# Projections and edge counting in one sequence, edge batches dealt 12, 52 and 20, and a normalisation inside the first SAGE layer

## The chip, the cores and the metric

The kernel runs on one NeuronCore of a Trainium2 chip. Its time is the device time of one launch in microseconds. Three runs of the kernel before gave 3145.24, 3153.11 and 3153.75, a median of 3153.11 us. Engines are named as the profile names them: PE is TensorE, DVE is VectorE, ACT is ScalarE, POOL is GpSimd and SP is SyncE; SP computes nothing here and issues DMAs.

## The reference, cut to what matters

The program is two layers of a graph network on 1250 nodes with 1024 features and 20000 directed edges plus 1250 self loops. The parts that the change touches are these:

```python
# layer 0
xn = _layernorm(x)
x0 = xn * rsqrt(mean(xn*xn) + EPS) * rms_w @ W_down        # GAT branch, 256 wide
xl, xr = (x0 @ Wl).reshape(n, 4, 64), (x0 @ Wr).reshape(n, 4, 64)
msg = xl[src] + xr[dst]                                    # one row per edge
e = einsum('ehd,hd->eh', where(msg > 0, msg, 0.2 * msg), att)
alpha = segment softmax of e over dst                      # then alpha-weighted sum of xl[src]
x = x + gat + linear_attention(xn) ; x = x + moe(_layernorm(x))
# layer 1
xn = _layernorm(x)
agg = segment_sum(h[src], dst); deg = segment_sum(1, dst)
h1 = relu(h @ W_self0 + (agg / max(deg, 1)) @ W_neigh0 + b0)   # SAGE layer 0 on h = xn
```

## The kernel before, in words

Nodes are taken in T = 10 tiles of R = 125 rows. The program is a row of stages ("phases"), each with one block of code for every engine and a barrier between two of them. The names of buffers carry the stage's name in the profile. In the profiled execution the stages around the change are: norm0 to about 60 us, the projections (`gat_project_phase`, proj) to 136, the counting of edges (`count_phase`) to 356, the first mixer (mix0) from 364 to 814, its output projection (out0) to 958, the attention over edges (gat), a choice of experts and the experts, then norm2 from 1626 and the first SAGE layer (sage0) from 1675.

Three pieces of work meet there.

*Projections.* Six units u of 24 matrix products each (two halves of the 256 columns by three chunks of nodes) make x0 in PSUM banks; ACT rounds (`d_hi`) and DVE makes the remainder (`d_lo`). Then ten tiles x turn x0 into rows of xl and xr, which SP stores in DRAM.

*Counting.* A matrix `at` of edge counts between all pairs of nodes is made tile by tile (c): DVE compares node numbers with edge ends and writes `hot_s` (1250 columns), ACT writes `hot_d`, PE multiplies them into `pa`, ACT copies `pa`, PE transposes it into `pt`, ACT copies that to `a_tr` and SP stores it as at[t]. ACT may overwrite `a_tr` only after the store before has landed (`s_st`). On the same queue SP issues the fills, 40 writes in two DMAs each that preset the dense score matrix.

*Edge batches.* The 21250 edges are 84 batches of 2 x 128 edges. For a batch b POOL issues four gathers (rows xl[src] and xr[dst], L521), DVE makes a step of four operations (L583 to L587, 8 scores an edge pair), and POOL issues two scatters into the dense score matrix (L528). The ring of gather buffers has RING = 6 places, POOL gathers AHEAD = 5 batches ahead, and scatters LAG = 8 batches behind at first and one behind later. `written(b)` says how many batches are scattered after turn b; it rises by two per turn for seven turns once b passes `COUNT_BATCHES`. Each scatter waits for the landing of the last one (`s_sc`). The diagonal of the score matrix, eleven small DMAs, goes ahead of the first scatter. DVE's steps stand at fixed places of its code: in count_phase after a tile's `hot_s`, in mix0 after the units named in `EDGE_AFTER` (six on each of eight column slabs of 128 columns), in out0 at the start and after numbered result tiles. `edges.gpsimd(pool, first, end)` is POOL's part in a stage: turns first to end of the loop, where turn b gathers batch b + 5.

*norm2 and sage0.* norm2 loads ten row tiles, normalises them on DVE and ACT, and PE transposes them into `layer_act_hi` and `layer_act_lo`. sage0 then splits a slab of weights in two parts (`split`, ACT then DVE), makes z = h @ W_neigh for ten tiles on PE, rounds it on ACT (`sage_z_hi`) and takes the remainder on DVE.

Of the kernel before, what the change touches and what calls it, by code (L numbers as in the profile page):

```python
# [5 lines left out]
F32 = mybir.dt.float32  # L6
# [9 lines left out]
N = 1250  # L16
# [99 lines left out]
def norm_phase(nc, name, src, act_hi, act_lo, ident, dst=None, rms=None, normalize=True, load=None, counts=None):  # L116
# [6 lines left out]
    with Phase(nc, name) as ph:  # L123
# [8 lines left out]
        pt = [ph.ps(f"pt{h}", [P, 2, BANK]) for h in range(2)]  # L132
        s_x = ph.sems("x_in", 2)
# [166 lines left out]
COUNT_BATCHES = 24  # L300
DEEP = 4
SLAB_BATCHES = 6
MIX_END = COUNT_BATCHES + SLAB_BATCHES * (D // (2 * HD))
# [14 lines left out]
class GatWeights:  # L318


    def __init__(self, ph, rms_w, w_down, wl, wr, att):
        self.sources = rms_w, w_down, wl, wr, att
        self.wd = ph.sb("wd", [P, KD, HID], F32)
# [15 lines left out]
def gat_project_phase(nc, act_hi, act_lo, rms, weights, xl, xr, loops, fill):  # L339

    with Phase(nc, "proj") as ph:
        wd, gain, wlr, attb = weights.wd, weights.gain, weights.wlr, weights.attb
        s_w, s_wlr, s_att = weights.s_w, weights.s_wlr, weights.s_att
        wd_hi, wd_lo = (ph.sb(f"wd_{s}", [P, KD, HID], F32R) for s in ("hi", "lo"))
        wlr_hi, wlr_lo = (ph.sb(f"wlr_{s}", [P, KH, 2 * HID], F32R) for s in ("hi", "lo"))
        d_hi, d_lo = (ph.sb(f"down_{s}", [P, KH, N], F32R) for s in ("hi", "lo"))  # L350
        out = ph.sb("out", [R, 2, 2, ROW], F32)
        self_ = ph.sb("self", [R, ROW], F32)
        slope = wd[:, 0:4, :].rearrange("p (k j) n -> p k (j n)", k=KH)
        lin = ph.sb("lin", [P, KH, 2 * HEADS], F32)
        lin_hi, lin_lo = (ph.sb(f"lin_{s}", [P, KH, 2 * HEADS], F32R) for s in ("hi", "lo"))
        s_link = ph.sem("link")
        bank = [ph.ps(f"bank{b}", [P, BANK]) for b in range(4)]
        plin = [ph.ps(f"plin{i}", [R, BANK]) for i in range(2)]
        s_lin, s_lhi, s_llo = ph.sem("lin"), ph.sem("lhi"), ph.sem("llo")
        s_gain = ph.sem("scaled")  # L360
        s_whi, s_wlo = ph.sem("whi"), ph.sem("wlo")
        s_mm, s_hi, s_lo = ph.sem("mm"), ph.sem("hi"), ph.sem("lo")
        s_xm, s_xo, s_st = ph.sem("xm"), ph.sem("xo"), ph.sems("st", 2)
        units = [(m, c) for m in range(KH) for c in range(len(CHUNKS))]
        with nc.Block() as block:
            @block.sync
            def _(sp):
                fill.issue(sp, 10)
                for t in range(T):
                    sp.wait_ge(s_xo, t + 1)  # L370
                    for j, x in enumerate((xl, xr)):
                        move_rows(sp, x[t * R:(t + 1) * R, :], out[:, t % 2, j, :], s_st[t % 2])
                for h in range(2):
                    sp.wait_ge(s_st[h], LANDED * T)

            @block.vector
            def _(dve):
                dve.wait_ge(s_w, 32)
                for k in range(KD):
                    dve.tensor_scalar(wd[:, k, :], wd[:, k, :], gain[:, k:k + 1], None, ALU.mult).then_inc(s_gain, 1)  # L380
                dve.wait_ge(s_whi, 1)
                dve.tensor_tensor(wd_lo[:, :, :], wd[:, :, :], wd_hi[:, :, :].bitcast(F32), ALU.subtract) \
                   .then_inc(s_wlo, 1)
                dve.wait_ge(s_whi, 2)
                dve.tensor_tensor(wlr_lo[:, :, :], wlr[:, :, :], wlr_hi[:, :, :].bitcast(F32), ALU.subtract) \
                   .then_inc(s_wlo, 1)
                dve.wait_ge(s_att, 16)
                dve.wait_ge(s_wlo, 1)
                dve.tensor_tensor(wd[:, 0:4, :],
                                  wlr[:, :, :].rearrange("p k (j n) -> p (k j) n", j=2),  # L390
                                  attb[:, :].unsqueeze(1).to_broadcast([P, 2 * KH, HID]), ALU.mult).then_inc(s_lin, 1)
                dve.wait_ge(s_lin, 1)
                dve.tensor_reduce(lin[:, :, :], slope.rearrange("p k (h d) -> p k h d", d=HD), AX.X, ALU.add) \
                   .then_inc(s_lin, 1)
                dve.wait_ge(s_lin, 2)
                dve.tensor_scalar(lin[:, :, :], lin[:, :, :], SLOPE, None, ALU.mult).then_inc(s_lin, 1)
                dve.tensor_scalar(attb[:, :], attb[:, :], 1.0 - SLOPE, None, ALU.mult).then_inc(s_lin, 1)
                dve.wait_ge(s_lhi, 1)
                dve.tensor_tensor(lin_lo[:, :, :], lin[:, :, :], lin_hi[:, :, :].bitcast(F32), ALU.subtract) \
                   .then_inc(s_llo, 1)  # L400
                dve.wait_ge(s_lin, 4)
                for u, (m, c) in enumerate(units):
                    o, n = CHUNKS[c]
                    dve.wait_ge(s_hi, u + 1)
                    dve.tensor_tensor(d_lo[:, m, o:o + n], bank[u % 4][:, 0:n], d_hi[:, m, o:o + n].bitcast(F32),
                                      ALU.subtract).then_inc(s_lo, 1)
                link = Link(dve, s_link)
                for t in range(T):
                    dve.wait_ge(s_xo, t + 1)
                    link(dve.tensor_tensor(self_[:, :], out[:, t % 2, 0, :], out[:, t % 2, 1, :], ALU.add))  # L410
                    link(dve.scalar_tensor_tensor(self_[:, 0:HID], self_[:, 0:HID], 0.0, attb[0:R, :], ALU.max, ALU.mult))
                    link(dve.tensor_reduce(loops[:, t, :], self_[:, 0:HID].rearrange("p (a d) -> p a d", a=HEADS), AX.X, ALU.add))
                    link(dve.tensor_tensor(loops[:, t, :], loops[:, t, :], self_[:, HID:], ALU.add))

            @block.scalar
            def _(act):
                act.wait_ge(s_gain, KD)
                act.activation(wd_hi[:, :, :], wd[:, :, :], ACT.Copy).then_inc(s_whi, 1)
                act.wait_ge(s_wlr, 32)
                act.activation(wlr_hi[:, :, :], wlr[:, :, :], ACT.Copy).then_inc(s_whi, 1)  # L420
                act.wait_ge(s_lin, 3)
                act.activation(lin_hi[:, :, :], lin[:, :, :], ACT.Copy).then_inc(s_lhi, 1)
                for u, (m, c) in enumerate(units):
# [14 lines left out]
            def _(pe):  # L438
                pe.wait_ge(s_wlo, 1)
                for u, (m, c) in enumerate(units):  # L440
                    o, n = CHUNKS[c]
                    if u >= 4:
                        pe.wait_ge(s_lo, u - 3)
# [2727 lines left out]
```

## Time and profile before

| what | us |
|---|---|
| median of three runs | 3153.11 |
| the profiled execution, its own time | 3166.66 |
| its span | 3165.0 |
| mean granted TensorE clock | 0.905 |
| busy: PE, DVE, ACT, POOL | 2668.0, 1632.4, 962.2, 786.2 |

The rows further down come from one profiled execution of the slowest core. In a timeline a row is start, duration, engine, line, operation, output and inputs, and in brackets how long the engine had been idle before it and what released it. "issue" means that nothing the profile shows was waited for. "POOLq" or "SPq" is the engine's own queue of instructions. In a row of windows each engine has its busy time and the number of its instructions; PEclk is the granted TensorE clock as a part of 2.4 GHz; the last two numbers are the mean busy share of the 16 DMA engines and what they moved in GB/s.

### The profile page before, as it was taken

Reading aid. Unit: us, or ns where it says so; the run is one execution under the profiler, and the core shown is the slowest. Engines: PE = TensorE matmul, PEld = TensorE weight load, DVE = VectorE, ACT = ScalarE, POOL = GpSimd, SP = SyncE. Lnnn points to the kernel's source line nnn. Section 1 sums busy time; section 2 is a strip of 40 time slices with the busy share of each in tenths; the row PEclk is TensorE's granted clock in tenths of the full one; section 3 lists DMA queues with packets and bytes.
Section 4 is the critical chain, followed back from the end, with each engine's and each line's share of the span. In section 5 each row is a group of like instructions: output and inputs, shape, how many; then the busy total and the mean of one; then the engine's idle time right before and its main releaser. Section 6 shows DMA issues by size and latency. Waiting matters only on the chain. (4 is left out here: it accounts for less than half of the span.)

```text
span 3165.0 us, 51908 instructions
## 1 busy us (share of the span) xinstructions
PE 2668.0 (84%) x19156; PEld 2512.9 (79%) x19156; DVE 1632.4 (52%) x3162; ACT 962.2 (30%) x1925; POOL 786.2 (25%) x779
## 2 busy tenths in 40 slices
PE   3877599999695984599958999899997989998278
PEld 3655599999595882588848999899997989997267
DVE  7487477777535975655553222254545232226455
ACT  4366333333103652054421000243343020011043
POOL 0277557777530320122200000000000000001254
PEclk8889799999796996599978999999998999999589
DMA  8563323333649855178644110111114661124073
GB/s 222 154 192 94 114 79 111 108 115 87 192 109 213 215 136 190 37 193 211 168 100 121 44 44 29 51 57 36 51 32 126 166 155 60 60 78 123 1 278 131
DMA packets 224457, 370.52 MB, mean 117 GB/s; under 512 B 38776, under 2 KB 166136, under 8 KB 222991
## 3 DMA queue, kind: packets, MB, share of 16 engines
q1 hardware_dynamic: 187809, 286.61, 31.6%
q0 software_dynamic: 36432, 80.98, 10.0%
q8 instruction: 142, 2.33, 0.3%
q14 instruction: 74, 0.61, 0.1%
HBM read 279.39 MB, written 99.46 MB: 120 GB/s over the span
## 5 line engine op out<-in xcount | busy, mean ns | idle before, releaser
L313 PE MATMUL mix_bank<-mix_wkv_hi,layer_act_hi 128*125 128x256 f32 x1280 | 360.3, 281 | 0.0
L314 PE MATMUL mix_bank<-mix_wkv_lo,layer_act_hi 128*125 128x256 f32 x1280 | 359.1, 281 | 0.0
L315 PE MATMUL mix_bank<-mix_wkv_hi,layer_act_lo 128*125 128x256 f32 x1280 | 359.0, 280 | 0.0
L313 PEld LDWEIGHTS mix_bank<-mix_wkv_hi,layer_act_hi 128*125 128x125 f32 x1280 | 237.5, 186 | 1.2 <-DVE mix_num L1357 1.1
L314 PEld LDWEIGHTS mix_bank<-mix_wkv_lo,layer_act_hi 128*125 128x125 f32 x1280 | 237.7, 186 | 0.3
L315 PEld LDWEIGHTS mix_bank<-mix_wkv_hi,layer_act_lo 128*125 128x125 f32 x1280 | 237.7, 186 | 0.0
L521 POOL DMA_INDIRECT edge_gl<-xl,edge_idx x168 | 174.8, 1041 | 189.9 <-POOLq L68 129.7
L528 POOL DMA_INDIRECT scores<-edge_e,edge_idx x168 | 176.2, 1049 | 146.6 <-DMA scores<-edge_e,edge_idx 106.2
L313 PE MATMUL sage_pz<-sage_wn_hi,layer_act_hi 128*125 128x256 f32 x640 | 181.9, 284 | 15.2 <-DVE sage_wn_lo L2546 15.2
L313 PE MATMUL out_bank<-out_w_hi,layer_act_hi 128*125 128x256 f32 x640 | 186.0, 291 | 9.7 <-DVE layer_act_lo L1699 7.6
L2682 PE MATMUL sage_pagg<-sage_z_hi,sage_cnt 125*125 125x256 f32 x800 | 192.8, 281 | 0.0
L2682 PE MATMUL sage_pagg<-sage_z_lo,sage_cnt 125*125 125x256 f32 x800 | 192.6, 281 | 0.0
L521 POOL DMA_INDIRECT edge_gr<-xr,edge_idx x168 | 172.7, 1028 | 51.2 <-issue 49.7
L314 PE MATMUL out_bank<-out_w_lo,layer_act_hi 128*125 128x256 f32 x640 | 182.3, 285 | 0.0
L313 PE MATMUL sage_pown<-sage_ws_hi,layer_act_hi 128*125 128x256 f32 x640 | 180.4, 282 | 2.1 <-DMA sage_cnt<-at 2.1
L315 PE MATMUL out_bank<-out_w_hi,layer_act_lo 128*125 128x256 f32 x640 | 182.1, 284 | 0.0
L314 PE MATMUL sage_pz<-sage_wn_lo,layer_act_hi 128*125 128x256 f32 x640 | 181.5, 284 | 0.0
L315 PE MATMUL sage_pz<-sage_wn_hi,layer_act_lo 128*125 128x256 f32 x640 | 181.1, 283 | 0.0
L314 PE MATMUL sage_pown<-sage_ws_lo,layer_act_hi 128*125 128x256 f32 x640 | 179.4, 280 | 0.0
L315 PE MATMUL sage_pown<-sage_ws_hi,layer_act_lo 128*125 128x256 f32 x640 | 179.3, 280 | 0.0
L840 PE MATMUL count_pa<-count_hot_s,count_hot_d 125*125 125x416 bf16 (+1 forms) x624 | 131.1, 369 | 26.9 <-DVE count_hot_s L754 24.1
L313 PE MATMUL mix_bank<-layer_act_hi,mix_wq_hi 128*128 128x416 f32 (+1 forms) x384 | 137.7, 359 | 14.5 <-DVE mix_wq_lo L1321 14.5
(522 smaller groups left out, 7472.1 us busy)
## 6 DMA issues: line engine op xcount, KB each, us to landing
ffn_raw<-in_L_ffn_w_dram SPq DMA_DIRECT2D x16, 2048.0 KB, 12.9
scores<-targets_hole SPq DMA_DIRECT2D x40, 546.9 KB
gat_sc<-scores SPq DMA_DIRECT2D x10, 2187.5 KB
block_raw<-in_L_ffn_W_dram SPq DMA_DIRECT2D x16, 1024.0 KB
mix_raw<-in_L_mix_w_qkv_dram SPq DMA_DIRECT2D x24, 512.0 KB
sage_cnt<-at SPq DMA_DIRECT2D x20, 546.9 KB
out_part<-mixt SPq DMA_DIRECT2D x16, 625.0 KB, 6.8
norm_x<-x SPq DMA_DIRECT2D x20, 448.0 KB
```

The source lines that it names most:

```text
L313: pe.matmul(out, lhs[0], rhs[0], start=first, stop=False)
L314: pe.matmul(out, lhs[0], rhs[1], start=False, stop=False)
L315: return pe.matmul(out, lhs[1], rhs[0], start=False, stop=last)
L521: pool.indirect_dma_start(buf[:, slot, j, :], None, x, self.at(row, EB * b + j)).then_inc(self.s_g[slot], 16)
L528: pool.indirect_dma_start(self.scores, self.at(2, k), self.e[:, k, :], None).then_inc(self.s_sc, 16)
L840: ins = pe.matmul(pa[:, c, 0:n], hot_d[:, j, :], hot_s[:, j, o:o + n], start=False, stop=False)
L2682: ins = pe.matmul(pagg[u % 2][:, 0:SLAB], cnt[:, t, k, :], z[s][:, k, :], start=(k, s) == (0, 0), stop=(k, s) == (T - 1, 1))
```

## The change

It has four parts.

1. *One stage for projections and counting.* `gat_project_phase` and `count_phase` become `front_phase`. PE, DVE and ACT run through one list: two units of the projection, count tile 0, four units, count tile 1, the ten row tiles, count tiles 2 to 9. The units use two PSUM banks instead of four; the small product for the attention's linear part sits at the end of the transposes' bank. DVE and ACT prepare the first group of the next count tile ahead of time. SP issues 10 fills, the row stores, 18 fills and then the stores of at[t]; the wait for the fills moves from POOL to SP at the end of the stage. POOL starts to gather only when all rows of xl and xr have landed.
2. *Batches.* Steps in the counting stage go from 24 to 12, in mix0 from 48 to 52 (one more in every second slab), in out0 from 12 to 20.
3. *POOL's ranges.* In each stage POOL's loop ends five turns earlier, so it gathers what this stage's steps take and no more. Together with the smaller count, the diagonal and the turns with two extra scatters come to lie in mix0.
4. *norm2 inside sage0.* Each row tile is normalised, transposed and then multiplied with the weights of the first slab; the second split of weights follows the ten tiles.

```diff
-COUNT_BATCHES = 24
+COUNT_BATCHES = 12
-SLAB_BATCHES = 6
-MIX_END = COUNT_BATCHES + SLAB_BATCHES * (D // (2 * HD))
+MIX_SLABS = D // (2 * HD)
+MIX_END = COUNT_BATCHES + len(EDGE_AFTER) * MIX_SLABS + MIX_SLABS // 2
...
     def diagonal(self, pool):
-        pool.wait_ge(self.fill.s_fill, self.fill.count)
...
+FRONT = [("u", 0), ("u", 1), ("c", 0)] + [("u", u) for u in range(2, KH * len(CHUNKS))] + [("c", 1)] \
+    + [("x", t) for t in range(T)] + [("c", t) for t in range(2, T)]
...
             def _(sp):
-                counts.fill.issue(sp, len(counts.fill.left))
+                fill.issue(sp, 10)
+                for t in range(T):
+                    sp.wait_ge(s_xo, t + 1)
+                    for j, x in enumerate((xl, xr)):
+                        move_rows(sp, x[t * R:(t + 1) * R, :], out[:, t % 2, j, :], s_row_st[t % 2])
+                fill.issue(sp, len(fill.left))
                 for t in range(T):
                     sp.wait_ge(s_sb, t + 1)
                     move_rows(sp, at[t], a_tr, s_st)
                 sp.wait_ge(s_st, LANDED * T)
+                sp.wait_ge(fill.s_fill, fill.count)
             @block.gpsimd
             def _(pool):
-                edges.gpsimd(pool, 0, COUNT_BATCHES)
+                for h in range(2):
+                    pool.wait_ge(s_row_st[h], LANDED * T)
+                edges.gpsimd(pool, 0, COUNT_BATCHES - AHEAD)
...
+                        with dve.Fori(1, num) as i:
+                            sources(lo, base, i)
+                        if j + 1 < T:
+                            now = spans(dve, j + 1)
+                            sources(now[0], now[2], 0)
+                        while todo.u < COUNT_BATCHES * max(0, j - 3) // (T - 4):
+                            todo.step()
...
+                def turned(t):
+                    act.wait_ge(s_at, t + 1)
+                    if t:
+                        act.wait_ge(s_st, LANDED * t)
...
-                    edges.gpsimd(pool, COUNT_BATCHES, MIX_END)
+                    edges.gpsimd(pool, COUNT_BATCHES - AHEAD, MIX_END - AHEAD)
...
+                    if todo is not None and i < len(flat) and flat[i][0] % 2 and flat[i][1] == "pair":
                         todo.step()
...
-                    edges.gpsimd(pool, MIX_END, BATCHES)
+                    edges.gpsimd(pool, MIX_END - AHEAD, BATCHES)
...
-                        if todo is not None and i in ((5, 9), (1, 4, 6, 9), (1, 4, 6, 9), (2, 5, 8))[g] and todo.left():
+                        if todo is not None and i in ((2, 5, 9), (1, 4, 6, 9), (1, 4, 6, 9), (1, 4, 6, 9))[g] and todo.left():
...
+                if new is not None:
+                    for t in range(T + 2):
+                        if t < T:
+                            new.first_half(dve, t)
+                            new.vector(dve, t)
+                        if t == 0:
+                            split(0)
+                        if 1 <= t <= T:
+                            new.remainder(dve, t - 1)
+                        if t >= 2:
+                            z_rest(t - 2)
+                    split(1)
...
-            norm_phase(nc, "norm2", xs[0], *act, ident, load=slabs[0].load)
-            sage_phase(nc, "sage0", *act, at, deg_inv, heavy, slabs[0], b0, None, hidden)
+            sage_phase(nc, "sage0", *act, at, deg_inv, heavy, slabs[0], b0, None, hidden, ident, fresh=xs[0])
```

On POOL, at the start of mix0, this stands before (edge_gl and edge_gr are the gathered rows of xl and xr, scores the score matrix):

```order
L1283 MEMSET mix_sums_f 128x256
L521 DMA edge_gl<-xl,edge_idx 128x260 [waits edge_e]
L521 DMA edge_gr<-xr,edge_idx 128x260
L528 DMA scores<-edge_e,edge_idx 1562500x4 [waits edge_sc,edge_e]
L521 DMA edge_gl<-xl,edge_idx 128x260
L521 DMA edge_gr<-xr,edge_idx 128x260
L528 DMA scores<-edge_e,edge_idx 1562500x4 [waits edge_sc]
```

And this stands there after (layer_loops holds the diagonal's scores):

```order
L1297 MEMSET mix_sums_f 128x256
L402 DMA edge_gl<-xl,edge_idx 128x260 [waits edge_e]
L402 DMA edge_gr<-xr,edge_idx 128x260
L402 DMA edge_gl<-xl,edge_idx 128x260
L402 DMA edge_gr<-xr,edge_idx 128x260
L416 DMA scores<-layer_loops 125x4 x9
L416 DMA scores<-layer_loops 124x4
L417 DMA scores<-layer_loops 4x1x1
L402 DMA edge_gl<-xl,edge_idx 128x260 [waits edge_e]
L402 DMA edge_gr<-xr,edge_idx 128x260
L409 DMA scores<-edge_e,edge_idx 1562500x4 [waits edge_sc,edge_e]
```

The gathers of the first turn are those of batch 12 instead of batch 29, no scatter has been issued yet, and the diagonal has moved here from the counting stage.

On SP, after the last row tile of the projections, this stands after the change, where the same fills and then the store of at[0] stood in a stage of their own before:

```order
L38 DMA xr<-proj_out 112x260
L38 DMA xr<-proj_out 13x260
L38 DMA scores<-targets_hole 112x5x250
L38 DMA scores<-targets_hole 13x5x250
L38 DMA scores<-targets_hole 112x5x250
```

The order of these DMAs on the queue is the old one; what has moved is the work of the other engines beside it, since count tiles 0 and 1 now stand ahead of the row tiles. On ACT, the end of count tile 2 after the change (proj_st is the landing of a store of at):

```order
L791 ACTIVATE proj_count_a_sb,proj_count_deg<-proj_count_pa 125x418 [waits proj_at,proj_a]
L791 ACTIVATE proj_count_a_sb,proj_count_deg<-proj_count_pa 125x416 x2
L750 ACTIVATE proj_count_a_tr<-proj_count_pt 125x500 [waits proj_st,proj_at]
L750 ACTIVATE proj_count_a_tr<-proj_count_pt 125x500
L750 ACTIVATE proj_count_a_tr<-proj_count_pt 125x250
```

The wait for the store of at[0] stands at the end of count tile 2 before and after; ahead of it are now the ten row tiles.

## Rows read from the trace of the kernel before

**Rows 1.** Windows by stage: counting, mix0, out0, before sage0; columns as told above.

```profile
136.00:347.00 211.00, 156.77 (x786) 110.19 (x786) 163.01 (x310) 137.29 (x402) 158.62 (x152) 0.87 0.55 154
...
364.00:814.00 450.00, 420.04 (x3072) 413.99 (x3072) 321.00 (x620) 155.27 (x393) 307.63 (x303) 0.97 0.35 102
...
814.00:958.00 144.00, 130.25 (x1034) 127.71 (x1034) 62.81 (x112) 19.14 (x24) 57.40 (x56) 0.93 0.57 156
...
1614.00:1675.00 61.00, 17.86 (x80) 16.04 (x80) 37.84 (x90) 18.50 (x31) 1.59 (x1) 0.57 0.39 109
```

**Rows 2.** Timeline of DVE: steps and hot_s in counting, steps and end of mix0.

```profile
152.27 0.69 DVE L583 TENSOR_TENSOR edge_gl<-edge_gl,edge_gr 128x520 f32<-128x520 f32 x1
...
154.53 0.69 DVE L583 TENSOR_TENSOR edge_gl<-edge_gl,edge_gr 128x520 f32<-128x520 f32 x1
...
159.42 2.76 DVE L754 TENSOR_SCALAR count_hot_s<-targets_node,targets_ends 125x1250 bf16<-125x1250 f16 x5 [2.56 <-issue]
...
333.20 0.69 DVE L583 TENSOR_TENSOR edge_gl<-edge_gl,edge_gr 128x520 f32<-128x520 f32 x1
...
375.80 0.69 DVE L583 TENSOR_TENSOR edge_gl<-edge_gl,edge_gr 128x520 f32<-128x520 f32 x1
...
778.92 0.70 DVE L583 TENSOR_TENSOR edge_gl<-edge_gl,edge_gr 128x520 f32<-128x520 f32 x1
...
797.40 1.02 DVE L1357 TENSOR_TENSOR mix_num<-mix_bank,mix_num 128x416 f32<-128x416 f32 x2
```

**Rows 3.** Windows of the gathers alone (L521), and what DVE's steps (L583) waited for.

```profile
371.00:470.00 99.00, 27.90 (x28) 0.99 0.28 83
...
470.00:627.00 157.00, 72.23 (x72) 1.00 0.37 107
...
814.00:892.00 78.00, 30.01 (x28) 0.87 0.81 226
...
  DMA edge_gr<-xr,edge_idx: 7.1, 4
```

**Rows 4.** Timeline of POOL: diagonal, stage starts, scatters, two batches without gaps.

```profile
210.73 5.59 POOL L536 DMA_DIRECT2D scores<-layer_loops  x10
...
363.62 0.20 POOL L1281 MEMSET mix_one<- 125x128 f32 x1 [7.25 <-POOLq L68]
...
427.93 1.00 POOL L528 DMA_INDIRECT scores<-edge_e,edge_idx  x1 [1.90 <-DMA scores<-edge_e,edge_idx]
...
433.24 0.97 POOL L528 DMA_INDIRECT scores<-edge_e,edge_idx  x1 [1.40 <-DMA scores<-edge_e,edge_idx]
...
792.94 0.99 POOL L528 DMA_INDIRECT scores<-edge_e,edge_idx  x1 [0.30 <-issue]
...
808.25 0.99 POOL L528 DMA_INDIRECT scores<-edge_e,edge_idx  x1 [0.30 <-issue]
...
814.15 0.53 POOL L1678 MEMSET out_nil<- 128x512 bf16 x1 [4.91 <-POOLq L68]
...
858.17 0.99 POOL L528 DMA_INDIRECT scores<-edge_e,edge_idx  x1 [4.57 <-DMA scores<-edge_e,edge_idx]
```

**Rows 5.** Timelines of SP's queue and of ACT in the counting stage.

```profile
135.33 53.36 SPq L38 DMA_DIRECT2D scores<-targets_hole  x36
...
320.81 23.73 SPq L38 DMA_DIRECT2D at<-count_a_tr  x6
...
199.34 1.34 ACT L810 ACTIVATE count_a_tr<-count_pt 125x500 f32<-125x500 f32 x3 [1.62 <-DMA at<-count_a_tr]
```

**Rows 6.** Timelines of SP, ACT and DVE: norm2 and sage0, and a norm in sage1.

```profile
1625.82 0.78 SPq L38 DMA_DIRECT2D norm_x<-x  x2
...
1709.68 0.39 ACT L2626 ACTIVATE sage_z_hi<-sage_pz 125x256 fp32r<-125x256 f32 x1 [2.45 <-PE sage_pz L315]
...
2872.91 0.81 DVE L2378 TENSOR_SCALAR sage_over<-layer_slab,sage_mv,sage_rstd 125x1024 f32<-125x1024 f32 x1
...
2878.65 0.81 DVE L2378 TENSOR_SCALAR sage_over<-layer_slab,sage_mv,sage_rstd 125x1024 f32<-125x1024 f32 x1
```

More of the change, by code:

```diff
@@ L132, in norm_phase @@
         pt = [ph.ps(f"pt{h}", [P, 2, BANK]) for h in range(2)]
+        if counts is not None:
+            counts.pm = ph.ps("pm", [P, 2, BANK])
         s_x = ph.sems("x_in", 2)
@@ L725, in count_phase @@
         s_hot, s_used, s_a, s_cp = ph.sem("hot"), ph.sem("used"), ph.sem("a"), ph.sem("cp")
         s_at, s_sb, s_st, s_link = ph.sem("at"), ph.sem("sb"), ph.sem("st"), ph.sem("link")
-        s_off, s_row = ph.sem("off"), ph.sem("row")
+        s_off, s_row, s_over, s_heavy = ph.sem("off"), ph.sem("row"), ph.sem("over"), ph.sem("heavy")
+        units = [(m, c) for m in range(KH) for c in range(len(CHUNKS))]
         with nc.Block() as block:
@@ L826, in transpose, with count @@
                     ins.then_inc(s_at, 1)
-                for t in range(T):
+                def count(t):
                     lo, num, base = spans(pe, t)
@@ L2464, in sage_phase @@
             xs = [whole_rows[:, i * D:(i + 1) * D] for i in range(2)] + [over[:, i, :] for i in range(2)]
-            norm = Normed(ph, xs, [over[:, 2 + i, :] for i in range(2)], wide_pz, dst, normed, act_hi, act_lo, ident)
+            norm = Normed(ph, xs, [over[:, 2 + i, :] for i in range(2)], wide_pz, dst, normed, act_hi, act_lo, ident,
+                          D - SLAB)
+        new = None
+        if fresh is not None:
+            new = Normed(ph, [fresh_x[:, i, :] for i in range(Normed.XS)], [fresh_y[:, i, :] for i in range(Normed.YS)],
+                         wide_late, fresh, None, act_hi, act_lo, ident, D)
         def result(u):
@@ L2485, in slab @@
                     slabs.load(sp, s)
+                if new is not None:
+                    for t in range(2):
+                        new.load(sp, t)
+                    slabs.load(sp)
+                    for t in range(2, Normed.XS):
+                        new.load(sp, t)
                 move_rows(sp, bb, bias.rearrange("(o n) -> o n", o=1).to_broadcast([R, D]), s_bias)
@@ L2491, in _ @@
                         slab(1)
+                    if new is not None and k + Normed.XS < T:
+                        new.load(sp, k + Normed.XS)
+                if new is not None:
+                    sp.wait_ge(new.s_tr, 2 * T)
                 more = is_heavy(sp)
@@ L2552, in _ @@
                 for g in range(NSLAB):
-                    for t in range(T):
+                    for t in range(T if g or new is None else 0):
                         u = T * g + t
@@ L2645, in _, with z_product @@
             def _(pe):
+                def z_product(u):
+                    if u >= 4:
+                        pe.wait_ge(s_zlo, u - 3)
+                    rows = slice(u % T * R, (u % T + 1) * R)
+                    for k in range(KD):
+                        ins = mm3(pe, pz[u % 4][:, 0:SLAB], (act_hi[:, k, rows], act_lo[:, k, rows]),
+                                  [x[:, k, :] for x in w[0]], k == 0, k == KD - 1)
+                    ins.then_inc(s_zm, 1)
+                if new is not None:
+                    for t in range(T + 1):
+                        if t < T:
+                            new.tensor(pe, t)
+                        if t == 0:
+                            pe.wait_ge(s_wlo, 1)
+                        else:
+                            pe.wait_ge(new.s_lo, 2 * t)
+                            z_product(t - 1)
                 more = is_heavy(pe)
```

409 lines of the change are left out of this document (209 added, 200 removed).

## The prediction

> **What bounds the kernel now.** I read the windows by stage first [rows 1]. In the two long stages that score the edges, TensorE is the bound: 420.04 us of 450.00 in the stage of the first mixer (mix0) and 130.25 of 144.00 in its output stage (out0). POOL, which issues the indirect DMAs of the 84 edge batches, is far from full: 307.63 and 57.40 us. In the stage that counts edges (136 to 347) no engine is full. Its pace is DVE's: between the first edge step of tile 0 (152.27) and that of tile 9 (333.20) lie 180.9 us [rows 2], 20.1 a tile, and after each tile DVE stands 2 to 3 us with issue alone, as the 2.56 us before 159.42.
>
> Then I read how POOL stands to its consumer. From 371 to 470 it issues the gathers of 7 batches, 14.1 us each; from 470 to 627 those of 18 batches, 8.72 each [rows 3]. POOL does not set that second pace, since DVE hardly waits for a gather at all (7.1 us, 4 times, over 84 steps [rows 3]). What POOL could do at best is seen at the end of mix0, where its gaps are all 0.30: from 792.94 to 808.25 two batches pass, 7.65 us each [rows 4]. So mix0 now has 8.72 us of TensorE work per batch against 7.65 of POOL work, 12% of slack, and a stock of 29 gathered batches for its start.
>
> **The change part by part.** The sum is made against the profiled execution (3166.66 us; its span is 3165.0), 13.6 above the median 3153.11.
>
> *Front.* The row tiles of the projection used to leave by 133, just ahead of the fills that start at 135.33 [rows 5]. Two count tiles now stand ahead of the last of them. A count tile without edge steps is 20.1 less 2.4 steps (24 over ten tiles) of 2.26, from 152.27 to 154.53 [rows 2], 14.7 us; so the rows end near 133 + 2 x 15 = 163. Counting tile 2 keeps ACT until about 179. ACT then needs the store of at[0], and SP issues that store behind the 18 fills that are left. Before, those 36 DMAs held SP's queue 53.36 us, from 135.33, and ACT's release on that store came at 199.34, 64 us after them [rows 5]. There it cost ACT only 1.62, since ACT was still counting tile 1 until just before. Now the fills start at 163 and the store lands at about 163 + 60 = 223, while ACT wants it at 179: 44 us in which ACT makes no hot_d, TensorE no counts and DVE soon no hot_s. After it: tile 3 to 235; tiles 4 to 9 with two edge steps each. Such a tile is 14.7 + 4.5 = 19.2, less most of the 2.56 that the prefetched first group takes away: 17.5. Six make 105, to 340. From the last tile's edge steps to the last landed store 14.6 (333.20 to 344.54 before [rows 2, 5], and 3 for the landing). That is 354.6, and 7.2 for the barrier (the 7.25 before 363.62 [rows 4]): mix0 begins at 361.8, not 363.6. **-2**, between -40 (no stall) and +10 (tiles at 19.2).
>
> The two accumulator banks instead of four, and the two extra PSUM sharings, I cost at nothing: ACT and DVE empty a bank while the 24 products of the other one run, and those are what hides it. Without that cover six units would each be late by the two copies, a few us in all, which is inside the +10.
>
> *mix0.* POOL enters it with 12 batches gathered and all but the last few stepped, where it had 29 gathered for 24 stepped. In mix0 it now has the gathers of 52 batches (12 to 63) and the diagonal, and in its turns 13 to 19 two extra scatters each, which were in the counting stage's last turns and this stage's first. TensorE wants a step every 52.3 / 6.5 = 8.0 us (six times 8.72 for a slab [rows 3], now 52 steps on 8 slabs), the first at 12 (375.80 [rows 2]). POOL's clock from mix0's start: gather 12 at 5.1, 13 at 13.8 (the ten diagonal DMAs are 5.59 [rows 4], 6.1 with the eleventh), 14 to 17 at 8.2 each: 47, ahead of DVE. Then seven turns with the extra scatters: two adjacent scatters take 5.31 (427.93 to 433.24 [rows 4]), so 7.65 + 5.31 = 13.0; the like stretch before took 14.1 [rows 3]; I take 13.4. Gather 24 is out at 141, while TensorE wants that step at 12 + 12 x 8.0 = 108: 35 us lost, and TensorE, busy 420 of 450 before, has nothing to make them up with. The other 39 at 8.2: I choose a value between 7.65 and 8.72, because the ring is now short and a part of POOL's time is waiting for a scatter to land. Gather 63 is out at 461. Then 2 to land, 2.3 for its step, 17 for what follows it (the last step began at 778.92, DVE's last operation ended at 798.4 [rows 2]), 2.5 for the store, 5 barrier: 490, against 450. **+40**. At 7.65 only the 35 stay, less the 8 by which POOL ended later than DVE before: +27. At 8.7 it is +59. DVE's waits reach TensorE because a step stands in DVE's order between two bank evacuations.
>
> *out0.* It had 7 gather batches and ended with TensorE. It now has 20. Five steps stand on DVE ahead of the last part of act_lo, without which no product can finish; their gathers used to be done when the stage began. Before, with the stage's loads in flight, the gathers of four batches went from 814.15 to 861.7 (three instructions behind the scatter at 858.17, which had waited 4.57 [rows 4]); all seven went at 11.1 each, at a DMA share of 0.81 [rows 3]. I take 47 for the first four and 8.3 for 16: the last gather is out at 179. Behind it stand 12 scatters with nothing between them, 2.66 each, 32; then 2 to land and 5 of barrier, of which the wait of 4.91 at 814.15 [rows 4] is the measure: 218 against 144. **+74**. TensorE's own way is shorter: products from about 57 (the fifth step), 127 of them, then the last step and store, about 190. At 7.65 throughout it is 153 + 29 + 7, +45; at 11.1 throughout +117.
>
> The Trainium skill (DMA: Bandwidth & Descriptors, section "Anatomy of one DMA — SWDGE (gpsimd) path") gives about 2.0 us fixed for one DMA issued from GpSimd. Adjacent scatters, each of which waits for the landing of the last, take 2.66 here [rows 4]; by the page's figure the 26 adjacent ones of the two stages would cost 52 us rather than 69, an estimate 17 us below my sum. The trace is used.
>
> *Norm and sage0.* The stage ran from the first load at 1625.82 to the last z tile at 1709.68 [rows 6]; TensorE was busy 17.86 of 61.00 us before it, at 0.57 of its clock [rows 1]. In the merged loop DVE carries the norm of a tile. The same helper's tile in sage1 takes 5.74 us (2872.91 to 2878.65 [rows 6]); there it also adds the aggregation, where the new loop has only the 0.4 of a z remainder, 0.7 less: 5.05. The split of the weights needs the slab, now issued behind two row tiles: 2 MB in all, 13 us at the 156 GB/s of out0's row [rows 1] and 2 to start, an estimate: about 1641. Nine more tiles at 5.05 give 1686.5, two trailing turns 1691; then the second split on ACT and DVE, an estimate of 4.6, which ran inside the loop before, to 1695.6, against 1709.8. **-14**, from -20 to +6.
>
> Sum: -2 + 40 + 74 - 14 = **+98**: 3265 for a profiled execution, and over the median 3153.1 + 98 = **3251**.
>
> **Rivals.** *The fills don't hold the store.* At -40 for the front instead of -2 the sum is +60: 3213. For it: ACT's 1.62 is the only wait on such a store that costs anything. Against: 64 us from the first fill to the first release, in one queue in program order. 0.15.
> *out0 stays at its contended pace.* Twenty batches at 11.1: +117 instead of +74, sum +141, 3294. For it: the 4.57 at 858.17. Against: that figure is from the 78 us in which the loads ran at a share of 0.81, the whole stage had 0.57 [rows 1, 3], and out0's loads are no more than before. 0.12.
> *Faster (the other side): the DMA engines stand emptier.* The fills and 29 batches of gathers ran side by side (DMA share 0.55 from 136 to 347 [rows 1]); now 12 batches do. If that emptiness let the store of at[0] through (-40), kept POOL at 7.65, and let adjacent scatters go at the 1.3 of every other POOL instruction (26 x 1.36 = 35 off), the sum is -40 + 27 + 45 - 14 - 35 = -17: 3136. It decides at the scatters: with the rest granted, they must be under 2.0 apart. For it: around 800 scatters that have gathers between them wait 0.30. Against: at 433.24 a scatter waits 1.40 for the last one in a stage with a DMA share of 0.35 [rows 1, 4]. 0.06, and 0.04 more for what ends within 0.3% (9 us, about what a measurement of this kernel can tell from no change).
> *The merged sage loop runs at half clock.* TensorE's short bursts between DVE's norms would then look like those of the stage before it, where the granted clock was 0.57 [rows 1], 1.2 GHz in most of it. A z tile of 2.84 us at 2.4 GHz (0.39 and 2.45 in the row of 1709.68 [rows 6]) becomes 5.7, with some 1.2 of transposes 6.9 a tile instead of 5.05: over eleven turns +20, and the sum +118, 3271. Against: in sage1 the like tiles, with more products, keep DVE's pace of 5.74. 0.05.
>
> The Trainium skill (TensorE: Matmul & The Clock Gate, section "Part 1: The HAM clock gate (the "warmup" mystery)") says that the slow clock is the default and that activity releases it. That is this rival's rule: a stage that pauses between bursts falls back. Of the norm stage the trace agrees (0.57); of such a merged loop no run here shows it yet.
>
> **How the numbers follow.** Forecast 0.58 (alone 3225 to 3280), the four rivals 0.15, 0.12, 0.06, 0.05, no change 0.04. The range of 3180 to 3300 leaves out the last case of no change, the faster one and a little at both ends of the others. Faster by over 0.3%: 0.06; within: 0.04; slower: 0.90.
>
> **What would show it.** Front: ACT idle some 40 us near 180, released by the DMA at<-count_a_tr, and mix0's first instruction near 362. mix0: DVE's idle time before edge steps goes from 7.1 us to above 40, put down to the gathers; POOL without gaps above 2 us except at scatters; stage near 490. out0: TensorE starts its products near 57 and is under 75% busy, twelve scatters stand last, stage near 218. Sage: the last z of slab 0 about 64 us after the norm's first load, not 84. I am wrong if mix0 keeps 450 us while POOL's batches stay above 8, or if ACT passes 180 without a wait.

## The result and the profile after

The changed kernel takes 3259.03 us (median of 8 runs, 3251.51 to 3271.7), the kernel before 3153.43 (8 runs, 3145.24 to 3158.01). The ratio is 1.0336 with a 95% interval of 1.0316 to 1.0356: 105.6 us slower. The forecast was 3251 us, and slower with a chance of 0.90.

Where the time went is read by the lengths of the stages. A stage begins here with POOL's first instruction in it, gat ends with the first load of the normalisation behind it, and the last column runs from norm2's first load to SP's first load for the second mixer (mix1). Lengths in us, each from one profiled execution; "early" stands for fills ahead of the rows.

| kernel | front to mix0 | mix0 | out0 | gat | norm2 and sage0 |
|---|---|---|---|---|---|
| before | 363.6 | 450.5 | 143.7 | 237.7 | 381.0 |
| changed | 346.6 | 486.4 | 228.0 | 238.6 | 369.5 |
| e3 before, norm merged | 359.4 | 448.8 | 141.6 | 232.4 | 369.6 |
| e4 before, 12/52/20 | 332.6 | 480.6 | 190.0 | 231.1 | 381.0 |
| e1 changed, lead kept | 363.6 | 481.6 | 192.2 | 231.7 | 369.8 |
| e2 changed, fills late | 310.4 | 486.0 | 227.0 | 232.5 | 369.6 |
| e9 changed, rows first | 314.2 | 486.5 | 229.0 | 232.1 | 370.6 |
| e6 early, LAG 2 | 332.5 | 456.0 | 230.1 | 232.3 | 369.8 |
| e5 24/48/12 | 418.9 | 447.1 | 143.9 | 229.1 | 369.3 |
| e7 24/48/12, early | 416.1 | 436.4 | 142.1 | 229.5 | 370.3 |
| e8 18/52/14, early | 363.0 | 443.2 | 143.4 | 230.5 | 370.4 |
| e10 24/48/12, rows first | 353.9 | 446.1 | 143.8 | 232.9 | 369.3 |
| e11 18/52/14, rows first | 334.9 | 452.5 | 148.9 | 230.4 | 369.1 |

The profiled execution of before was 13.2 above its median, and the changed one 2.5 below its own. That is why the stages of this pair add to only about 90. The profile of e3, the kernel before with one late stage changed, gives the same code in front at 359.4, 448.8 and 141.6; its first instructions on POOL in mix0, out0 and gat are these:

```profile
359.36 0.20 POOL L1281 MEMSET mix_one<- 125x128 f32 x1 [7.25 <-POOLq L68]
...
808.14 0.53 POOL L1678 MEMSET out_nil<- 128x512 bf16 x1 [4.91 <-POOLq L68]
...
949.74 0.17 POOL L941 MEMSET gat_vals<- 125x80 f32 x1 [20.95 <-POOLq L68]
```

Against these the change costs -12.8 in front, +37.6 in mix0, +86.4 in out0 and +6 in gat, and the merged norm gives 11.4 back: +106 in all, close to the 105.6 of the medians. The agreement is partly luck: nothing in gat was changed, and its 6 us are what single profiles differ by there (237.7 before and 238.6 changed, 229 to 233 in the eleven others).

Windows by stage of the changed kernel, with busy us and number of instructions of PE, PEld, DVE, ACT and POOL, then PEclk, DMA share and GB/s:

```profile
157.00:347.00 190.00, 123.00 (x644) 88.30 (x644) 112.20 (x222) 108.61 (x317) 49.01 (x51) 0.84 0.46 127
...
347.00:833.00 486.00, 429.76 (x3072) 421.58 (x3072) 330.11 (x636) 154.69 (x393) 332.81 (x336) 0.94 0.34 99
...
833.00:1061.00 228.00, 140.14 (x1034) 136.78 (x1034) 79.36 (x144) 19.21 (x24) 135.59 (x134) 0.79 0.47 129
...
1730.00:1809.00 79.00, 51.69 (x373) 48.07 (x374) 51.17 (x125) 20.52 (x43) 0.00 (x0) 0.82 0.70 178
```

They answer [rows 1]. POOL is busy about as long as before, but elsewhere: 49.01 us in front (before 158.62 in the counting stage), 332.81 in mix0 (307.63) and 135.59 in out0 (57.40). In out0 PE is busy 61% of the stage, where it was 90%. In these windows "front" begins at 157, where the rows are out, and the counting of before at 136.

The front: SP's fills, ACT's wait for the store behind them, and the first instruction of mix0.

```profile
157.24 47.62 SPq L38 DMA_DIRECT2D scores<-targets_hole  x36
...
213.60 1.34 ACT L750 ACTIVATE proj_count_a_tr<-proj_count_pt 125x500 f32<-125x500 f32 x3 [36.93 <-DMA at<-proj_count_a_tr]
...
346.60 0.21 POOL L1295 MEMSET mix_one<- 125x128 f32 x1 [52.04 <-POOLq L68]
```

The rows answer [rows 5]. The 36 DMAs are issued from 157.24 on, the store of at[0] stands behind them, and ACT has stood 36.93 us when it is released at 213.60. POOL has issued the gathers for the 12 steps of the front and has nothing left to do there; it stands 52.04 us ahead of mix0.

DVE's waits ahead of the steps, all 84, and the longest one in mix0:

```profile
  DMA edge_gr<-xr,edge_idx: 162.2, 33
...
480.14 0.70 DVE L463 TENSOR_TENSOR edge_gl<-edge_gl,edge_gr 128x520 f32<-128x520 f32 x1 [12.00 <-DMA edge_gr<-xr,edge_idx]
```

The 7.1 us of [rows 3] have become 162.2. By batch, 62 lie in mix0, most of it in steps 20 to 25, the rest in out0.

POOL's timeline: the diagonal in mix0, out0's start, and its end.

```profile
352.03 5.32 POOL L416 DMA_DIRECT2D scores<-layer_loops  x10
...
833.02 0.53 POOL L1694 MEMSET out_nil<- 128x512 bf16 x1 [19.10 <-POOLq L68]
...
1019.96 0.95 POOL L402 DMA_INDIRECT edge_gr<-xr,edge_idx  x1 [0.30 <-issue]
...
1021.21 0.99 POOL L409 DMA_INDIRECT scores<-edge_e,edge_idx  x1 [0.30 <-issue]
...
1053.02 0.97 POOL L409 DMA_INDIRECT scores<-edge_e,edge_idx  x1 [1.41 <-DMA scores<-edge_e,edge_idx]
...
1060.97 0.17 POOL L956 MEMSET gat_vals<- 125x80 f32 x1 [6.99 <-POOLq L68]
```

The last gather of out0 is issued at 1019.96, 187 us after the stage began. Thirteen scatters follow, 1021.21 to 1053.02, twelve intervals of 2.4 to 3.0 us, 2.65 in the mean, and gat begins at 1060.97.

The merged norm, SP's first load, DVE's normalisation of two tiles that are six apart, and ACT's last z tile:

```profile
1730.44 0.78 SPq L38 DMA_DIRECT2D sage_fresh_x<-x  x2
...
1757.09 0.81 DVE L2395 TENSOR_SCALAR sage_fresh_y<-sage_fresh_x,sage_mv,sage_rstd 125x1024 f32<-125x1024 f32 x1
...
1787.29 0.81 DVE L2395 TENSOR_SCALAR sage_fresh_y<-sage_fresh_x,sage_mv,sage_rstd 125x1024 f32<-125x1024 f32 x1
...
1795.31 0.38 ACT L2673 ACTIVATE sage_z_hi<-sage_pz 125x256 fp32r<-125x256 f32 x1 [2.46 <-PE sage_pz L318]
```

Six tiles take 30.20 us, 5.03 each, and from the load to the last z tile pass 65 us, where [rows 6] had 84.

### The profile page after: what moved, and what is told of

It is laid out like the page before. It is cut to its first block and busy times, and to the rows that moved or that the text cites. A ratio compares the mean times of both kernels' runs of the same rounds, so it can differ in the third digit from the quotient of the medians.

```text
span 3254.5 us, 51715 instructions
## 1 busy us (share of the span) xinstructions
PE 2671.8 (82%) x19156; PEld 2515.4 (77%) x19156; DVE 1633.4 (50%) x3182; ACT 955.9 (29%) x1926; POOL 771.5 (24%) x779
## 5 line engine op out<-in xcount | busy, mean ns | idle before, releaser
L820 PE MATMUL proj_count_pa<-proj_count_hot_s,proj_count_hot_d 125*125 125x416 bf16 (+1 forms) x624 | 125.5, 357 | 42.8 <-ACT proj_count_hot_d L741 35.3
L316 PEld LDWEIGHTS out_bank<-out_w_hi,layer_act_hi 128*125 128x125 f32 x640 | 125.7, 196 | 44.8 <-issue 21.4
```

The lines of the kernel that those rows point to most:

```text
L316: pe.matmul(out, lhs[0], rhs[0], start=first, stop=False)
L820: ins = pe.matmul(pa[:, c, 0:n], hot_d[:, j, :], hot_s[:, j, o:o + n], start=False, stop=False)
```

## The experiments

They were run in three groups, each beside the kernel before on the same chip; its medians there were 3151.15, 3167.20 and 3154.36, so ratios are compared and not times. The "lead" is the five batches that POOL of before gathers in one stage for the first steps of the next one. "Catch-up" turns are the seven in which POOL issues two extra scatters. Three theories were at stake: A, that the lost lead at each stage's start is what mix0 lost; B, that POOL's total work behind the front decides; and that the pieces of the front explain the rest.

**e1, the lead kept.** The edit gives POOL its old ranges (and its old wait for the fills ahead of the diagonal); the steps stay 12, 52, 20.

```diff
-                edges.gpsimd(pool, 0, COUNT_BATCHES - AHEAD)
+                edges.gpsimd(pool, 0, COUNT_BATCHES)
...
-                    edges.gpsimd(pool, COUNT_BATCHES - AHEAD, MIX_END - AHEAD)
+                    edges.gpsimd(pool, COUNT_BATCHES, MIX_END)
...
-                    edges.gpsimd(pool, MIX_END - AHEAD, BATCHES)
+                    edges.gpsimd(pool, MIX_END, BATCHES)
```

> The changed kernel with POOL's loop ranges as before the change: the gathers run five batches ahead over the stage boundaries (17 batches, the diagonal and the first scatters in front; 52 in mix0; 15 in out0); the split 12, 52, 20 of the steps stays. Theory A (the lost lead at each stage's start is what costs in mix0, POOL's throughput what costs in out0): mix0 falls from 486 to about 455, out0 from 228 to about 185, together near 3185. Theory B (only POOL's total work counts): POOL has five batches and the diagonal less behind the front, 5 x 7.65 + 6 = 44 us, near 3215. Theory C (the split of steps alone costs, the lead nothing): no change, 3259.

Measured: 3226.15, ratio 1.0234 (1.0196 to 1.0272), nearest to B's 3215. out0 lost 36 us, but mix0 only 5, and the front is 17 longer: the gathers of batches 12 to 16, the diagonal and the first scatters lie there again, and POOL, which stands 81.9 us for DVE's steps in this front, is done with them only after the last steps. A's 455 for the length of mix0 is refuted. The end of mix0 shows why: DVE's last operation, POOL's last gather and its first instruction in out0:

```profile
816.20 1.02 DVE L1372 TENSOR_TENSOR mix_num<-mix_bank,mix_num 128x416 f32<-128x416 f32 x2
...
836.09 0.95 POOL L402 DMA_INDIRECT edge_gr<-xr,edge_idx  x1 [0.30 <-issue]
...
845.21 0.52 POOL L1695 MEMSET out_nil<- 128x512 bf16 x1 [6.88 <-POOLq L68]
```

DVE is done at 817.2, 453.6 us after the stage's start, and POOL goes on for another 21 us with the gathers of the five batches ahead. So DVE and TensorE did end mix0 30 us sooner than in the changed kernel (483.3; some 6 of the 30 are the diagonal), as A has it, and POOL's own work gave most of it back. A lead is work done earlier, and an engine that is the bound has to do it inside the stage. By the ratios it saved 32 us over the whole, less than the 38 of five batches.

**e2, fills late.** Two fills are issued behind each store of at instead of 18 ahead of the first.

```diff
-                fill.issue(sp, len(fill.left))
                 for t in range(T):
                     sp.wait_ge(s_sb, t + 1)
                     move_rows(sp, at[t], a_tr, s_st)
+                    fill.issue(sp, 2)
```

> The changed kernel with SP's order changed: the 18 late fills no longer stand ahead of the store of at[0], two of them are issued behind each store of at. My theory (ACT's wait of 36.9 us at 213.6 comes from the queue order alone): the wait falls under 3 us, mix0 begins near 312 instead of 346.6, and as nothing in mix0 depends on it the time is near 3224. Rival: the fills then land late and hold the end of the front, or POOL's 12 batches of gathers become its bound; mix0 begins at 335 or later and the time is 3250.

Measured: 3216.53, ratio 1.0214 (1.0177 to 1.0252). The front ends at 310.4; ACT's one wait for a store is now 4.24 us, at 301.99 (under 3 was expected). mix0 and out0 stay at 486.0 and 227.0. This shows that the wait of 36.93 us came from the order on SP's queue.

**e3, only the merged norm, on the kernel before.** The edit is part 4 of the change.

> The kernel before with only norm2 merged into sage0. My forecast of this part was -14; in the changed kernel the stages norm2 and sage0 together take 369.5 us instead of 381.0. So 11 to 14 us faster than before, near 3141. Rival (the shorter stage is given back by the experts or the mixer behind it): within 3 us of before.

Measured: 3143.74 against 3151.15, ratio 0.9975 (0.9959 to 0.9992), a gain of 3 to 13 us by the interval, and 11.4 in the last column of the table. Of the parts that were run, it is the only one that gains behind the front.

**e4, only the split 12, 52, 20, on the kernel before.** DVE's extra steps in mix0 and out0 stand where the change has them; those lines are left out here.

```diff
-COUNT_BATCHES = 24
+COUNT_BATCHES = 12
-MIX_END = COUNT_BATCHES + SLAB_BATCHES * (D // (2 * HD))
+MIX_SLABS = D // (2 * HD)
+MIX_END = COUNT_BATCHES + SLAB_BATCHES * MIX_SLABS + MIX_SLABS // 2
...
```

> The kernel before with only the steps split 12, 52, 20 instead of 24, 48, 12; POOL keeps gathering five batches ahead over the boundaries, counting and projections stay apart. Theory A (a lead carried over the boundary shields mix0, and only out0 becomes POOL's): counting is 27 us shorter (12 steps of 2.26 on DVE), mix0 0 to 15 longer, out0 35 to 45 longer: 10 to 30 slower, near 3173. Theory B (POOL's total work counts: twelve batches more behind the front, 92 us, less 27): 65 slower, near 3218.

Measured: 3204.8, ratio 1.0166 (1.0129 to 1.0204), some 52 us. The counting is 27 to 31 us shorter, mix0 30 longer, out0 46 longer. B's 65 is the nearer one, though just above the interval's 41 to 64; A's 10 to 30 is out. Half of the whole loss is thus the split of the steps alone.

**e5, the changed kernel with 24, 48, 12 and the lead.** The constants and result tiles of before, POOL's ranges as in e1, and the 24 steps three after each count tile:

```diff
-COUNT_BATCHES = 12
+COUNT_BATCHES = 24
...
-                        while todo.u < COUNT_BATCHES * max(0, j - 3) // (T - 4):
+                        while todo.u < COUNT_BATCHES * max(0, j - 1) // (T - 2):
```

> The changed kernel with the split 24, 48, 12 and POOL's ranges as before the change; the 24 steps of the front stand three after each count tile from tile 2 on; SP's order of fills stays, with its wait. Theory B (POOL's total work behind the front decides): mix0 and out0 return to 450 and 144, the front is 347 + 12 x 2.26 = 374, less up to 14 of steps that lie in ACT's wait, and the sum with the merged norm is near 3145, at or below before's 3151. Rival (the merged front itself costs, since POOL starts its gathers at 159 instead of 139 and waits for the fills): the front ends at 380 or later, or mix0 keeps over 465; 3170 or more.

Measured: 3203.33, ratio 1.0136 (1.0101 to 1.0172). mix0 and out0 are back at 447.1 and 143.9, as B has it, but the front ends at 418.9: the rival held. Last instruction of DVE in front and first in mix0, last of POOL and its first:

```profile
377.05 0.15 DVE L726 TENSOR_SCALAR all_heavy<-proj_bank 1x1 int32<-1x1 f32 x1
...
419.19 0.33 DVE L1380 CAST mix_kv_hi<-mix_one 125x128 fp32r<-125x128 f32 x1 [41.99 <-POOL mix_eps L1297]
...
410.20 0.99 POOL L409 DMA_INDIRECT scores<-edge_e,edge_idx  x1 [0.30 <-issue]
...
418.95 0.20 POOL L1296 MEMSET mix_one<- 125x128 f32 x1 [7.77 <-POOLq L68]
```

DVE has done everything at 377.2 and stands 41.99 us for POOL, whose 29 batches began only at 158.57 and then stood 36.90 us on DVE's steps, which ACT's wait held up.

**e6, all fills early and LAG 2.** With the split 12, 52, 20 and the changed ranges:

```diff
-LAG = 8
+LAG = 2
...
-                fill.issue(sp, 10)
+                fill.issue(sp, len(fill.left))
+                sp.wait_ge(s_sb, 1)
+                move_rows(sp, at[0], a_tr, s_st)
```

> The changed kernel, split 12, 52, 20 and POOL's ranges as changed, but all 28 fills and the store of at[0] are issued ahead of the row stores, and LAG is 2 instead of 8, so that the diagonal and the first scatters go out in front and mix0 has one extra pair of scatters instead of seven. My sum had 35 us in mix0 for the diagonal and the catch-up turns: mix0 falls from 486 to about 452, the front ends near 310, out0 stays at 228, the time is near 3188. Rival (mix0 is long because 52 batches are POOL's own pace, the catch-up is only where it shows): mix0 stays at 475 or more, near 3212.

Measured: 3211.07, ratio 1.0151 (1.0129 to 1.0174). POOL's first gather, first instruction of mix0 and of out0:

```profile
184.89 1.13 POOL L402 DMA_INDIRECT edge_gl<-xl,edge_idx  x1 [179.43 <-DMA xr<-proj_out]
...
332.50 0.20 POOL L1297 MEMSET mix_one<- 125x128 f32 x1 [43.01 <-POOLq L68]
...
788.49 0.52 POOL L1696 MEMSET out_nil<- 128x512 bf16 x1 [20.48 <-POOLq L68]
```

mix0 is 456.0 instead of 486.4. The diagonal and six of the seven catch-up turns (one is left) were 30 us of it, the rival's 475 is out. The front missed its 310: the fills hold SP until 146, so the rows leave at 183 instead of 157, and POOL starts 26 us later.

**e7, e6 with 24, 48, 12 and the lead.** The two edits above together.

> As the run with the early fills and LAG 2, but with the split 24, 48, 12 and the gathers five batches ahead over the boundaries. No wait of ACT in front, no catch-up in mix0: the front at 310 + 27 = 337, mix0 near 446, out0 near 143, so 3151 - 27 - 5 - 10 = 3110. Rival (early fills slow the row stores, and the lead makes POOL finish the front late): front at 355, near 3130.

Measured: 3191.24, ratio 1.0089 (1.0065 to 1.0112). mix0 is 436.4, the shortest of all, but the front ends at 416.1: POOL, which starts at 180, issues its last gather of 29 batches at 405, 7.7 us a batch. Both expectations, in ratios 0.987 and 0.993, missed by some 50 and 70 us, for one reason: I had taken the front for DVE's.

**e8, the same with 18, 52, 14.**

> The same with 18, 52, 14. Six steps fewer in front are 14 us on DVE. If POOL's work in mix0, 52 batches at 7.65 to 8.0 = 398 to 416, stays under TensorE's 436, mix0 keeps about 450 and out0 has nine gather batches instead of seven, so it stays under 150: near 3100. Rival (the middle of the range is POOL's again, as with 12, 52, 20): mix0 above 465 or out0 above 160, 3125 or more.

Measured: 3149.62, ratio 0.9948 (0.9928 to 0.9969). mix0 443.2 and out0 143.4 came as expected, the front ends at 363.0 and not at 323, again with POOL's start; so the ratio missed the expected 0.984.

This run has the 52 steps of e6 in mix0, its early fills and its LAG 2, but it has the lead. DVE's last operation in mix0, in the changed kernel, e6 and e8:

```profile
828.89 1.02 DVE L1371 TENSOR_TENSOR mix_num<-mix_bank,mix_num 128x416 f32<-128x416 f32 x2
...
784.24 1.02 DVE L1373 TENSOR_TENSOR mix_num<-mix_bank,mix_num 128x416 f32<-128x416 f32 x2
...
796.22 1.02 DVE L1373 TENSOR_TENSOR mix_num<-mix_bank,mix_num 128x416 f32<-128x416 f32 x2
```

From the stage's start these ends are 483.3, 452.8 and 434.3 us, and 434.8 before. The first difference is the diagonal and the catch-up. The second, 18.5, goes with the lead, though the split outside mix0 differs too.

**e9, the rows first.** One list and the waits that belong to it:

```diff
-FRONT = [("u", 0), ("u", 1), ("c", 0)] + [("u", u) for u in range(2, KH * len(CHUNKS))] + [("c", 1)] \
-    + [("x", t) for t in range(T)] + [("c", t) for t in range(2, T)]
+FRONT = [("u", u) for u in range(KH * len(CHUNKS))] + [("x", t) for t in range(T)] + [("c", t) for t in range(T)]
```

> The changed kernel with one list changed: on PE, DVE and ACT the ten row tiles stand right behind the six units, and all ten count tiles after them. Split 12, 52, 20, POOL's ranges and SP's order stay as changed. If ACT's wait on the store of at[0] comes from count tiles 0 and 1 standing ahead of the rows, it is gone (under 3 us), and POOL gathers from about 137 instead of 159; the front ends near 305 instead of 346.6. Theory B (POOL's work behind the front decides): mix0 stays at 486 and out0 at 228, ratio to before 3151/3151 + (98 - 40)/3151 = 1.019. Rival (an earlier POOL gains there too): 1.01.

Measured: 3230.8, ratio 1.0242 (1.0212 to 1.0272), above the expected 1.019. SP's fills, ACT's wait and mix0's start:

```profile
123.35 49.32 SPq L38 DMA_DIRECT2D scores<-targets_hole  x36
...
182.35 1.34 ACT L749 ACTIVATE proj_count_a_tr<-proj_count_pt 125x500 f32<-125x500 f32 x3 [7.84 <-DMA at<-proj_count_a_tr]
...
314.18 0.20 POOL L1293 MEMSET mix_one<- 125x128 f32 x1 [51.24 <-POOLq L68]
```

The wait is 7.84 us instead of 36.93 (not under 3, as expected), the front 32 shorter, 9 us less than expected. mix0 and out0 do not move at all, though POOL could start 34 us earlier: with 12 steps in front it has nothing more to do there.

**e10 and e11, rows first with more batches in front.** e10 is 24, 48, 12 with the lead and LAG 8; e11 is this:

```diff
-LAG = 8
-COUNT_BATCHES = 12
+LAG = 4
+COUNT_BATCHES = 18
...
-                        while todo.u < COUNT_BATCHES * max(0, j - 3) // (T - 4):
+                        while todo.u < COUNT_BATCHES * (j + 1) // T:
```

> Rows first, split 24, 48, 12, lead over the boundaries, LAG 8: before's kernel with projections and counting in one stage and the merged norm. DVE's work ends near 320. Theory B: POOL has 29 batches of gathers in front, 139 to 356 before, and starts at about 137 again: the front ends near 358, mix0 448, out0 143, ratio 0.995. Rival (DVE is the front's bound): the front ends near 328, ratio 0.986.

> Rows first, split 18, 52, 14, lead over the boundaries, LAG 4. POOL has 23 batches in front, 6 x 8.4 = 50 us fewer than with 24, so it ends near 308 and DVE near 307: the front ends near 318. mix0 was 443 and out0 143 with this split. Ratio (3151 - 45 - 7 - 10) / 3151 = 0.980. Rival (fewer scatters done in front come back as catch-up turns in mix0, or the gathers of six batches more press on out0): mix0 above 455 or out0 above 155, ratio 0.988.

Measured: e10 3137.91, ratio 0.9943 (0.9921 to 0.9964), its front at 353.9, B's number. e11 3127.32, ratio 0.9896 (0.9862 to 0.993), the fastest of all: 27 us under before on that chip. Its windows by stage, front, mix0 and out0:

```profile
135.00:335.00 200.00, 148.83 (x783) 106.88 (x781) 146.96 (x282) 133.90 (x392) 134.35 (x132) 0.90 0.54 148
...
335.00:787.00 452.00, 420.23 (x3072) 414.84 (x3072) 329.22 (x636) 154.95 (x393) 324.55 (x321) 0.96 0.37 107
...
787.00:936.00 149.00, 128.87 (x1034) 126.01 (x1034) 66.77 (x120) 19.14 (x24) 69.21 (x67) 0.92 0.59 158
```

The ratio is the rival's rather than mine. The front is 17 us longer than expected; POOL waits 11.38 there for the fills ahead of the diagonal. mix0 keeps three catch-up turns and takes 452.5. POOL still ends both stages (DVE is done at 321.0 in front, and 434.1 after the start of mix0), but its 528 us are dealt so that the steps hardly wait: 134.35, 324.55 and 69.21. DVE's wait ahead of all steps is back to this:

```profile
  DMA edge_gr<-xr,edge_idx: 8.7, 2
```

## Why the prediction was right, step by step

*Front.* Forecast -2, measured -17 in the pair of profiles, -13 against the profile of e3; with -15 in the pair this is the largest miss in us. The mechanism was there, place and releaser included. Sizes were off by a few us each: rows out at 157, not 163; the store landed 56 us after the first fill, where 60 was taken, so the wait is 36.9 and not 44; and from there to mix0 133 us pass instead of 139, since the tiles from step to step take about 16.5 and not 17.5.

*mix0.* Forecast +40, measured +36 to +38. Gather 24 was put at 141 after the stage's start and is issued at 144; the other 39 were put at 8.2 each and take 8.2. e6 prices the catch-up with the diagonal at 30 us, where the sum had lost 35. But the sum laid these 35 us to turns that were there before as well. The section on the change and the prediction put them in the counting stage, at least in part; by the ranges they are turns 25 to 31, and mix0 began with turn 24. Their extra scatters lie 24 to 115 us after its start ([rows 4] shows one at 433.24), and DVE waited 7.1 us in all. The lead of five batches had covered them. Without it, and with a step wanted every 8.0 us instead of 8.72, they show: a turn takes 13.3 from gather 17 to 24. From 520 on TensorE is the bound again, and DVE waits under 4 us for gathers:

```profile
520.00:833.00 313.00, 298.45 (x2184) 294.25 (x2182) 239.62 (x456) 109.18 (x281) 219.71 (x218) 0.98 0.35 103
```

So catch-up and lost lead act together, as e1, e6 and e8 show; the length of mix0 under e1 hides it, since there POOL ends the stage.

*out0.* Forecast +74, measured +84 to +86. The first four gather batches ended 37 us after the stage's start, where 47 was taken, but the other 16 went at 9.46 each, (1019.96 - 868.68) / 16, where I had 8.3: 10 us less and 18 us more. The last scatters took 32, as forecast. The mis-sized term is this pace. The contended pace of 11.1, the second rival, did not last: all twenty batches take 9.4 in the mean.

*Norm and sage0.* Forecast -14, measured -11.4; 5.03 us a tile against 5.05. The loop with the second split behind it ends 69.4 us after the first load (1797.53 + 2.29), where 69.8 was forecast. The missing 3 us are behind it: the first result is stored 9.3 us later, where it was 6.0 after the last z tile before. TensorE has stood 4.95 us for the weights of the next product, and its clock was low then:

```profile
1800.23 0.58 PE L316 MATMUL sage_pown<-sage_ws_hi,layer_act_hi 128*125 128x256 f32 x1 [4.95 <-DVE sage_ws_lo L2583]
...
1795.00:1806.00 11.00, 6.05 (x30) 5.84 (x29) 2.97 (x3) 2.18 (x2) 0.00 (x0) 0.69 0.00 0
```

The 24 products that follow take 5.3 us, where they took 3.0 at a granted clock of 1.00 before.

*The rivals.* "The fills don't hold the store" and "the merged sage loop runs at half clock" are out: 36.93 us of wait; and 0.82 of the clock in 1730 to 1809, with 0.50 up to 1750, ahead of z0, and 0.93 behind it. "Faster" had its condition at scatters under 2.0 apart, and they are 2.4 to 3.0. By the 2.0 us of the Trainium skill (DMA: Bandwidth & Descriptors, section "Anatomy of one DMA — SWDGE (gpsimd) path") the sum would have been an estimated 17 us lower. The last scatters stand 2.65 apart, so the trace's price was the right one.

*The total.* +98 forecast, +105.6 measured. The four misses (-11 or -15 in front, -2 to -4 in mix0, +10 to +12 in out0, +3 in sage) partly cancel. That is luck: the total is better than its terms.

The trace says where out0's slower pace comes from. POOL's wait for the last scatter's landing, and DVE's wait for a gather behind it, in the middle of out0; then the windows of ten batches and of the last five:

```profile
926.50 0.98 POOL L409 DMA_INDIRECT scores<-edge_e,edge_idx  x1 [4.04 <-DMA scores<-edge_e,edge_idx]
...
928.10 0.70 DVE L463 TENSOR_TENSOR edge_gl<-edge_gl,edge_gr 128x520 f32<-128x520 f32 x1 [7.93 <-DMA edge_gr<-xr,edge_idx]
...
883.00:980.00 97.00, 78.95 (x599) 77.52 (x598) 39.52 (x79) 6.96 (x12) 59.95 (x61) 0.89 0.58 150
...
980.00:1021.00 41.00, 32.90 (x265) 32.49 (x263) 16.25 (x34) 0.00 (x0) 30.97 (x31) 0.96 0.40 110
```

The 15 batches from 882.82 on take 22 us more than 7.65 each. Waits like the first make up some 20 of them. DVE's own slots are not what holds POOL: DVE stands for a gather ahead of most steps. The ten batches up to 980 go at 9.7 with a DMA share of 0.58, the last five at 8.0 with 0.40. That other DMAs slow the landing fits this; no run shows it.

## What to carry to other kernels

Ask of an engine that is 25% busy where its work may lie at all: POOL could gather only between the rows and the last steps, and in that stretch it was close to full, so the twelve steps that e4 moved out of the front made mix0 and out0 76 to 80 us longer, 6.3 to 6.7 each, while they take 2.3 each on DVE. Before merging two stages look at what the first one hands to a third (the rows for the gathers): two count tiles ahead of them moved POOL's start by 23 to 34 us. And a lead over a boundary covers a passing stretch in which the leading engine is slow, but adds no throughput: that engine does the work at the end of the stage before.

## What the runs showed that was not expected

The fills are dear to issue: their last 36 DMAs took SP 47.6 to 57.3 us, 1.3 to 1.6 each, and in e6 sixty of them from 58.9 us on took 87.3, 1.5 each, while the two DMAs of a row store take 0.77. So a stretch of SP that looked empty was not long enough. From 176 to 214 the DMA share of the changed kernel is 1.00 at 271 GB/s, and the store of at[0], issued at 204.90, landed only at 213.6; it may have waited for the DMA engines as well as for its turn.
